# The first batch's routing weights: two pairs spread by TensorE and ScalarE, six pairs by transfers of their own

### What is the reference?

```python
logits = x @ classifier_weight.T                       # 40 experts: 32 routed, 8 zero
scores = softmax(logits)
_, topk_idx = top_k(scores + bias, 6)
topk_w = take_along_axis(scores, topk_idx, axis=1) * 2.5
w_full = zeros((T, 40)).at[arange(T)[:, None], topk_idx].add(topk_w)
out0 = x * w_full[:, 32:].sum(axis=-1, keepdims=True)  # zero experts
def body(out, xs):                                     # the 32 routed ones
    Wgu, Wd, we = xs
    gate, up = split(x @ Wgu.T, 2, axis=-1)
    y = silu(gate) * up @ Wd.T
    return out + we[:, None] * y, None
```

### What was edited?

For the first batch alone: after the third pair, TensorE multiplies a selection matrix (`early_own`, 33x128, made by POOL in the set-up) by `weight_t` for pairs 0 and 1, into the banks of the preparation and of the down products, and ScalarE copies each result to where the transfer used to put it. Pairs 2 to 7 are read back from `kept_w` one by one, each with a semaphore of its own; groups 2 and 3 are read as before, and the zero experts' row after group 2. The zero experts' product and the steps of the second batch's preparation come some pairs later, and POOL's first addition waits until the first batch's z is written.

```diff
+        EARLY = 2
+        FIRST = 2 * GROUP
+        EARLY_B = (PREP_B, DOWN_B)
...
-                    for e2 in range(2):
+                    if n == 0 and g == 0:
+                        for k in range(EARLY, FIRST):
+                            for e2 in range(2):
+                                sp.dma_start(route_w[k // GROUP][e2 * INNER:(e2 + 1) * INNER, k % GROUP, :],
+                                             kept_w[par, 1 + 2 * k + e2:1 + 2 * k + e2 + 1, :]
+                                             .broadcast_to([INNER, 512])).then_inc(in_early[k - EARLY], 16)
+                    for e2 in range(2 if n or g >= FIRST // GROUP else 0):
...
-                    if g == 0:
+                    if g == (0 if n else 2):
...
+            for k in range(EARLY):
+                const(g.tensor_copy(early_own[:, k, :].rearrange("p (e n) -> p e n", e=2),
+                                    ident[0:E_R + 1, 1 + 2 * k:1 + 2 * k + 2].unsqueeze(2).broadcast_to([E_R + 1, 2, INNER])))
...
-                    if has_next and p == 2:
+                    if has_next and p == (5 if late else 2):
                         prepare_lo(c + 1, 1 - par)
-                    if has_two and p == 5:
+                    if has_two and p == (7 if late else 5):
                         prepare_x1(c + 2)
...
             prepare_rstd(0)
+            pool.wait_ge(z_done, 1)
             prepare_x1(1)
...
                     if not has_prev and p == 2:
                         prepare_weights(0)
+                        for k in range(EARLY):
+                            act.wait_ge(early_mm, k + 1)
+                            a.activation(route_w[0][:, k, :], bank[:, EARLY_B[k], :], ACT.Identity).then_inc(early_done, 1)
                     if p >= LEAD or has_prev:
                         high_part(q - LEAD, (p - LEAD) % 4)
-                    if has_next and p == 1:
+                    if not has_prev and p == 1:
+                        prepare_z(1)
+                    if has_next and p == (1 if has_prev else 4):
                         prepare_h2(c + 1, 1 - par)
-                    if has_next and p == 5:
+                    if has_next and p == (5 if has_prev else 6):
                         prepare_exp(c + 1)
-                    if has_next and p == 11:
+                    if has_next and p == (11 if has_prev else 12):
                         prepare_weights(c + 1)
...
             prepare_exp(0)
-            prepare_z(1)
             experts(0, 0, False, True, True)
...
-                if p % GROUP == 0:
+                if c == 0 and p < EARLY:
+                    dve.wait_ge(early_done, p + 1)
+                elif c == 0 and p < FIRST:
+                    dve.wait_ge(in_early[p - EARLY], 32)
...
-                    if p == 4:
+                    if p == (4 if has_prev else 11):
                         zero_experts(c, par)
-                    if has_next and p == 7:
+                    if has_next and p == 7 + late:
                         prepare_sum(c + 1)
                         prepare_scores(c + 1)
...
                     if not has_prev and p == 2:
                         prepare_weights(0)
+                        pe.wait_ge(weight_t_done, 1)
+                        for k in range(EARLY):
+                            mm(bank[:, EARLY_B[k], :], early_own[:, k, :], weight_t, start=True, stop=True).then_inc(early_mm, 1)
...
-                    if has_next and p == 0:
+                    if has_next and p == (0 if has_prev else 3):
                         prepare_zt(c + 1)
-                    if has_next and p == (3 if has_prev else 4):
+                    if has_next and p == (3 if has_prev else 5):
                         prepare_logits(c + 1, 1 - par)
-                    if has_two and p == 6:
+                    if has_two and p == (6 if has_prev else 7):
                         prepare_y(c + 2, par)
...
-                    if has_next and p == 11:
+                    if has_next and p == (11 if has_prev else 12):
                         prepare_weights(c + 1)
```

More of the change, by code:

```diff
@@ L86, in adaln_block @@
         zero_bf = sb("zero_bf", [P, P], BF16)
+        early_own = sb("early_own", [E_R + 1, 2, P])
         c_row = sb("c_row", [B, P])
@@ L262, in adaln_block @@
         in_route = [sem(f"in_route{g}") for g in range(PAIRS // 4)]
+        in_early = [sem(f"in_early{k}") for k in range(FIRST - EARLY)]
+        early_mm = sem("early_mm")
+        early_done = sem("early_done")
         silu_done = sem("silu_done")
@@ L488, in experts @@
             def experts(c, par, has_next, has_two):
+                late = c == 0
                 for p in range(PAIRS):
@@ L997, in weigh @@
                 dve.wait_ge(gated_done, q + 1)
-                if p % GROUP == 0:
+                if c == 0 and p < EARLY:
+                    dve.wait_ge(early_done, p + 1)
+                elif c == 0 and p < FIRST:
+                    dve.wait_ge(in_early[p - EARLY], 32)
+                elif p % GROUP == 0 and p < FIRST:
+                    dve.wait_ge(in_route[p // GROUP], c * 32)
+                elif p % GROUP == 0:
                     dve.wait_ge(in_route[p // GROUP], (c + 1) * 32)
@@ L1003, in experts @@
             def experts(c, par, has_prev, has_next, has_two):
+                late = 0 if has_prev else 1
                 for p in range(PAIRS):
@@ L1013, in experts @@
                         weigh(q - LEAD, PAIRS + p - LEAD, c - 1)
-                    if p == 4:
+                    if p == (4 if has_prev else 11):
                         zero_experts(c, par)
-                    if has_next and p == 7:
+                    if has_next and p == 7 + late:
                         prepare_sum(c + 1)
                         prepare_scores(c + 1)
-                    if has_next and p == 8:
+                    if has_next and p == 8 + late:
                         prepare_mark(c + 1)
-                    if has_next and p == 9:
+                    if has_next and p == 9 + late:
                         prepare_weights(c + 1)
@@ L1026, in experts @@
                         take_up(q, p)
-                    if has_next and p == 4:
+                    if has_next and p == 4 + late:
                         at[0] = 0
                         prepare_shift(c + 1)
-                    if has_two and p == 6:
+                    if has_two and p == 6 + late:
                         prepare_v(c + 2)
-                    if has_next and p == 7:
+                    if has_next and p == 7 + late:
                         prepare_top(c + 1)
@@ L1240, in prepare_zt @@
                 pe.wait_ge(z_done, n + 1)
+                if n == 1:
+                    pe.wait_ge(early_done, 1)
                 if not isinstance(n, int) or n > 1:
@@ L1259, in prepare_weights @@
                 if isinstance(n, int) and n == 0:
-                    pe.wait_ge(h2t_done, 2)
+                    pe.wait_ge(shifted_done, 1)
                 elif isinstance(n, int) and n == 1:
@@ L1277, in down_product @@
                     wait(pe, f_done, c)
+                    pe.wait_ge(early_done, EARLY)
                 pe.wait_ge(lo_done, q + 1)
@@ L1317, in experts @@
                         transpose_down(c - 1, c + 1, c + 3 if has_two else B)
-                    if has_next and p == 11:
+                    if has_next and p == (11 if has_prev else 12):
                         prepare_weights(c + 1)
-            pe.wait_ge(pool_const, N_SETUP_CONST + 2)
+            pe.wait_ge(pool_const, N_SETUP_CONST + 2 + EARLY)
             prepare_y(1, 1)
```

### Where does the old version spend its time?

The page is one execution under the profiler, slowest core; times in us unless marked ns, Lnnn a source line. Parts: engine busy times, 40 slices in busy tenths (PEclk is TensorE's granted clock), DMA queues, the critical chain, the costliest instruction groups (busy, mean ns, idle before and its releaser), DMA issues.

```text
span 427.4 us, 6241 instructions
## 1 busy us (share of the span) xinstructions
PE 386.6 (90%) x1817; PEld 297.3 (70%) x1817; DVE 298.6 (70%) x767; ACT 247.2 (58%) x464; POOL 244.2 (57%) x271
## 2 busy tenths in 40 slices
PE   8476549999829999999999999999999999999995
PEld 5332248776518778778878877888787787788883
DVE  4997966626516976695697669568766966867763
ACT  4798216433607575667657566755766576565551
POOL 5687980002206775676568567655755776476562
PEclk9779869999976999999999999999999999999999
DMA  8790000000079269419804941990495199059500
GB/s 232 129 182 1 1 0 2 0 2 0 2 161 209 56 129 201 96 56 222 173 25 113 216 98 44 223 185 25 102 220 105 32 224 195 25 120 219 113 2 25
DMA packets 33738, 44.47 MB, mean 104 GB/s; under 512 B 2397, under 2 KB 15904, under 8 KB 33704
## 3 DMA queue, kind: packets, MB, share of 16 engines
q1 hardware_dynamic: 33688, 44.07, 49.3%
q10 hardware_dynamic: 16, 0.00, 0.0%
HBM read 41.43 MB, written 2.64 MB: 103 GB/s over the span
## 4 chain that ended last, share of the span: by engine, by line
PE 79%; ACT 6%; DVE 6%; DMA 4%; POOL 2%; issue 1%; SPq 1%; POOLq 0%; DVEq 0%; ACTq 0%
PE bank L1270 22%; PE bank L1272 21%; PE bank L1271 21%; PE bank L1170 3%; PE bank L1191 2%; ACT h_all L537 2%; ACT xn_all L545 2%; PE bank L1266 2%; PE bank L1207 2%; DMA x_all<-in_L_attn_x_dram 2%; DMA x_all<-kept_w 2%; PE bank L1254 2%; PE bank L1165 2%; PE bank L1185 1%; DVE xn_all L799 1%
## 5 line engine op out<-in xcount | busy, mean ns | idle before, releaser
L494 POOL TENSOR_TENSOR act_lo<-gu_raw,act_hi 128x512 fp32r<-128x512 f32 x127 | 165.0, 1304 | 116.1 <-ACT act_hi L645 109.5
L993 DVE TENSOR_TENSOR bank<-gu_raw,bank 128x512 f32<-128x512 f32 x128 | 88.4, 691 | 76.1 <-PE bank L1272 38.6
L1270 PE MATMUL bank<-h_hi,w_hi 128*128 128x512 f32 x256 | 105.7, 413 | 8.3 <-DVE gu_raw L1001 8.3
L645 ACT ACTIVATE act_hi<-gu_raw 128x512 fp32r<-128x512 f32 x128 | 80.2, 627 | 54.9 <-DVE gu_raw L1001 51.4
L652 ACT ACTIVATE gu_raw<-bank 128x512 f32<-128x512 f32 x128 | 75.6, 592 | 62.5 <-PE bank L1272 62.4
L1272 PE MATMUL bank<-h_hi,w_lo 128*128 128x512 f32 x256 | 102.2, 399 | 0.0
L1271 PE MATMUL bank<-h_lo,w_hi 128*128 128x512 f32 x256 | 102.2, 399 | 0.0
L1270 PEld LDWEIGHTS bank<-h_hi,w_hi 128*128 128x128 f32 x256 | 48.7, 190 | 21.4 <-DVE gu_raw L1001 8.7
L1272 PEld LDWEIGHTS bank<-h_hi,w_lo 128*128 128x128 f32 x256 | 48.7, 190 | 11.7
L1271 PEld LDWEIGHTS bank<-h_lo,w_hi 128*128 128x128 f32 x256 | 48.7, 190 | 10.2
L1270 PE MATMUL bank<-act_hi,w_hi 128*128 128x512 f32 x128 | 51.4, 402 | 0.6 <-POOL act_lo L494 0.6
(11 more groups left out here) (161 smaller groups left out, 556.9 us busy)
## 6 DMA issues: line engine op xcount, KB each, us to landing
x_all<-kept_w SPq DMA_DIRECT2D x16, 512.0 KB, 6.0
rows_room<-kept_w SPq DMA_DIRECT2D x16, 512.0 KB, 10.7
scan_in<-kept_w SPq DMA_DIRECT2D x16, 512.0 KB, 14.3
route_own<-kept_w SPq DMA_DIRECT2D x16, 512.0 KB, 13.8
x_all<-in_L_attn_x_dram SPq DMA_DIRECT2D x4, 512.0 KB, 7.0
gu_raw<-_L_ffn_gate_up_proj_dram SPq DMA_DIRECT2D x4, 512.0 KB, 9.7
rows_room<-kept_w SPq DMA_DIRECT2D x8, 256.0 KB, 7.2
out_dram<-dn_raw SPq DMA_DIRECT2D x8, 256.0 KB, 2.3
```

The source lines that it names most:

```text
L494: g.tensor_tensor(act_lo[:, p % 4, :], act4[:, p % 4, :], act_hi[:, p % 4, :].bitcast(F32), ALU.subtract).then_inc(lo_done, 1)
L645: a.activation(act_hi[:, slot, :], act4[:, slot, :], ACT.Identity).then_inc(hi_done, 1)
L993: v.tensor_tensor(bank[:, UP_B[p % 4], :], silu_g[:, p % 2, :], bank[:, UP_B[p % 4], :], ALU.mult).then_inc(gated_done, 1)
L1270: mm(dst, w_hi[:, which, pair, :], hi, start=first, stop=False)
```

### What were the times without the change?

| | before |
|---|---|
| median of the runs | 429.1 us |
| profiled execution | 429.11 us |
| its span | 427.4 us |
| TensorE busy | 386.6 us (90%) |
| VectorE busy | 298.6 us (70%) |
| ScalarE busy | 247.2 us (58%) |
| POOL busy | 244.2 us (57%) |
| first expert products start | 109.56 us |

### What happened to the run time?

Change in run time: -2.3%.

| | before | after |
|---|---|---|
| median of the runs | 429.08 us | 419.28 us (418.71 to 419.73) |
| ratio, 95% interval | | 0.9767 (0.974 to 0.9794) |
| profiled execution | 429.11 us | 418.71 us |
| its span | 427.4 us | 416.9 us |
| TensorE's waits for other engines, 100 us to the end | 11.8 us | 3.1 us |

The change makes the kernel 9.8 us faster by the medians.

The account below looks back on a forecast made before the run. TensorE was taken to bound the kernel where the change acts. Terms of -13.9 + 2 + 0.7 + 0.8 + 0.3 were given as about -10 to -11 us, forecasting 418.6 us, range 416.6 to 421.2.

Parts of the forecast that it names:

- The spread: On TensorE's path in the first batch: two float32 products, about 1 us each, and 0.7 us waiting for ScalarE's weights copy.
- The wait of 8.28 us: First batch, TensorE idle until VectorE has pair 0's spread weights: most of the 8.28 us goes.
- The 1.70 us: TensorE's wait for the second batch's z before its transposes: all 1.70 us goes, as the transposes come three pairs later.
- Holding POOL's addition: First batch, POOL's addition held until z is written: may give 0.4 us more.
- The wait of the second batch's logits for h2: ScalarE takes pair 2's high part before the second batch's h2, so the logits wait another 0.5 to 1 us.
- The low clock: TensorE after the 8.28 us idle, to about 135.5 us: clock 0.50 for 7.4 us, losing 3.5 us; most goes.
- The step that failed: VectorE now has the zero experts in its fullest stretch, costing perhaps 0.3 us.

### Why was the prediction right, and where a step was off?

The forecast was 418.6 us, a gain of about 10 to 11 us (its terms add up to 10.1, which is 419.0 us); measured were 419.28 us against 429.08, a gain of 9.8 us, ratio 0.9767 (0.974 to 0.9794).

The main cause is the one it named: in the first batch TensorE stood idle for 8.28 us until a group of four pairs of spread weights had come back from HBM, and that wait is gone: the changed kernel's TensorE waits for other engines for 3.1 us in all from 100 us on, where it waited 11.8. With the new order but the old transfers and no spread the kernel took 425.97 us, with TensorE still idle for 7.90 us; so the order, with POOL's held addition, brings 3.1 us and the way the weights arrive the other 6.7 us. Of these neither part alone is enough: small transfers without the spread took 421.49 us, the spread with larger transfers 421.49 us too. The spread covers the time until the first transfer lands (without it TensorE is idle for 3.95 us), and the small transfer lets pair 2's weights land in 3.03 us and not in 6.8 (with larger ones h2, the rows that the second batch's experts read, is late, since it stands behind pair 2 on ScalarE, and TensorE waits 1.43 us for it).

Term by term, from the profiled runs:

- The wait of 8.28 us was forecast to go, and went. The 1.70 us ahead of the second batch's transposes went too.
- Holding POOL's addition until z, the first batch's normed rows, is written was put at 0.4 us and gave 0.7. The four steps of z took 2.12 us beside that addition and take 1.11 us without it, and from POOL's `rs` (the scale of these rows) to the first expert product are 6.38 us (102.15 to 108.53), where they were 7.04 (102.52 to 109.56). The first product starts 1.0 us earlier, but 0.4 us of that is there before the hold acts. Profiles differ by as much without it: in the kernel before with products of zeros added behind this point, `rs` starts at 102.01 us.
- The spread was put at 2.7 us of TensorE's time, products and waiting. Between the weights' products and pair 3 there are 2.6 us.
- The wait of the second batch's logits for h2 was put at 0.5 to 1 us. TensorE's weight load ahead of them waits 0.31 us, but the logits start 0.27 us after the product before them, where 0.23 us is the usual distance; it costs about 0.1 us.
- The low clock was put at 3.5 us as if all of it were TensorE's to win. It holds 7.4 us at half rate, about 3.7 us. But when products of zeros kept the clock of the kernel before at 1.00 through the wait, TensorE was 0.1 us ahead at pair 4's up product, 3.6 us ahead at the third batch's `y` (a product of its scan) and 1.6 us ahead some 13 us later, and the time was 427.28 us, a ratio of 0.9979 (0.9946 to 1.0013). Behind the wait silu stands behind two table loads of 1.28 us, and VectorE is full (4.89 of the 5 us from 140 us); they give back 2.0 us of what TensorE wins.
- The step that failed: "VectorE has the zero experts now in its fullest stretch, for perhaps 0.3 us". VectorE does make TensorE wait, but not with the zero experts. TensorE's idle time there is 1.0 us, and the two pairs with the waits take 2.8 and 2.9 us from product to product, where 2.1 is usual: 1.6 us. With the zero experts moved three pairs on the idle time stayed at 1.0 us (418.77 us, ratio 0.9747, 0.9707 to 0.9786). What does it is POOL: the change moved the second batch's low part of h2 beside VectorE's scores, and two operations of 0.33 us took 1.01 and 1.30 us. With the low part moved away they took 0.32 and 0.33 us and the wait was gone; since that put it too late for the second batch's first product, which waited 4.44 us, this kernel took 424.58 us.

By the starts of TensorE's products the changed kernel's profile is 0.37 us ahead before the change acts. The sum goes on from there, in us:

| up to | before | after | ahead | won on the way | put at |
|---|---|---|---|---|---|
| first expert product | 109.56 | 108.53 | 1.03 | 0.66, the hold | 0.4 |
| pair 4's up product | 128.06 | 119.20 | 8.86 | 7.83, the two waits less the spread | 7.3 |
| third batch's `y` | 137.42 | 127.20 | 12.32 | 3.46, the clock less the wait for h2 | 2.7 |
| second batch's weights | 148.89 | 140.25 | 10.74 | -1.58, VectorE | -0.3 |

The last two rows count a further pair of 2.10 us that is done by then. The spans differ by 10.5 us, the medians by 9.8. VectorE cost 1.3 us more than forecast and the other three stretches won 1.6 us more, so part of the closeness is luck.

The Trainium skill (SBUF — State Buffer, "Who interferes with whom") says that a VectorE instruction with two SBUF inputs contends with a GpSimd (POOL) instruction that reads SBUF, that the port pair they share is an exclusive lock, and that the order of issue decides who blocks. The trace agrees: where TensorE waits for `weigh`, the score, with both inputs in SBUF, grew from 0.32 to 1.01 us and ended 0.17 us after the POOL subtraction that was under way when it started, while `weigh`, with one input in PSUM, took 0.68 us beside POOL and 0.69 us at 116.52 us without it. In the kernel before, a biased score that started 0.03 us ahead of a POOL subtraction took its 0.33 us, and the subtraction took 1.46 us where 1.30 is usual.

### What carries over to other kernels?

A first batch has nothing earlier to hide its preparation in, so look there for a wait on a round trip through memory; bring the first pieces by an engine that is there anyway, and cut the next transfer to what the first consumer needs. Each of the two alone left 2.2 us on the table here. When work is moved to fill a gap, check on the timeline which operations of VectorE and POOL it now puts side by side (two operations grew from 0.33 to 1.01 and 1.30 us here), and count what a faster engine wins only as far as the next engine's own chain allows.

### What was not expected of the hardware?

The granted clock did not follow the length of the idle time alone. In the kernel before, a wait of 1.70 us on TensorE left it at 1.00 up to 120 us, and it fell to 0.50 at 122 us, in the wait of 8.28 us. With the spread and larger transfers it was at 0.50 from 125 to 128 us, behind a wait of 1.43 us that ended at 123.69 us. With only the low part moved to a later pair, the same instructions as in the changed kernel up to there, it was at 0.50 from 118 to 120 us, after a wait of 0.68 us at 114 us, where the profiled run of the changed kernel had 1.00 after the same wait. So a single profile says little on a wait that short.

A switch of ScalarE's table cost its load alone: a high part ended at 125.76 us, the load took 1.28 us from 125.78 us, and the exponential began at 127.07 us. The Trainium skill (ScalarE: Activation LUTs, "What ACT_TABLE_LOAD costs") gives 1283 ns for the load, which agrees, and 2.66 us for a switch with its drain, which this trace does not show; the measurement decides.
